# Corner sums of keys and values on VectorE, one transpose of the summed keys on TensorE, values copied by ScalarE, row maximum negated in place

## The diff under test

VectorE adds corner pairs for keys and values in one operation, and sums the two halves into a new buffer KV for keys and values, on all 128 partitions. TensorE transposes the summed keys, two transposes for each group in place of eight products, and waits for the sum instead of the weighting. ScalarE copies the values from KV into their masked layout. The row maximum is negated by the reduction, and the separate multiplication goes. Before KV is written anew, VectorE waits for the transposes and the copies of the group before.

```diff
+        self.KV = m.sb("KV", [P, 2, GATHERS, HD])
 # ScalarE, behind the four activations that make KM
                 last.then_inc(self.km_ready, 1)
+                if w >= VS:
+                    act.wait_ge(self.o_ready, w - VS + 1)
+                for p2 in range(2):
+                    r = slice(p2 * Q, (p2 + 1) * Q)
+                    last = act.activation(self.vals[w % VS][r, p2, :, 0:HD], self.KV[r, 1, :, :], ACT.Copy)
+                last.then_inc(self.vals_ready, 1)
 # TensorE
-                pe.wait_ge(self.kv_ready, v + 1)
+                pe.wait_ge(self.vals_ready, v + 1)
...
-                pe.wait_ge(self.samples_used, w + 1)
+                pe.wait_ge(self.kv_ready, w + 1)
                 for p in range(2):
-                    for corner in range(CORNERS):
-                        mm = pe.matmul(self.kt_ps[:, p * P:(p + 1) * P], self.M[:, corner, 0, p * 2 * HEADS:(p + 1) * 2 * HEADS, :].rearrange("p n d -> p (n d)"), ident[:, :],
-                                       start=corner == 0, stop=corner == CORNERS - 1)
+                    mm = pe.transpose(self.kt_ps[:, p * P:(p + 1) * P], self.KV[:, 0, p * 2 * HEADS:(p + 1) * 2 * HEADS, :].rearrange("p n d -> p (n d)"), ident[:, :])
                 mm.then_inc(self.ktps_ready, 1)
 # VectorE
-                dve.tensor_reduce(self.mx[:, :], S[...], AX.X, ALU.max).then_inc(self.max_ready, 1)
-                dve.wait_ge(self.max_ready, u + 1)
-                dve.tensor_scalar(self.mx[:, :], self.mx[:, :], -1.0, None, ALU.mult).then_inc(self.s_ready, 1)
+                dve.tensor_reduce(self.mx[:, :], S[...], AX.X, ALU.max, negate=True).then_inc(self.s_ready, 1)
...
-                dve.tensor_tensor(M[:, 0:2, 1, :, :], M[:, 0:2, 1, :, :], M[:, 2:4, 1, :, :], ALU.add).then_inc(self.summed, 1)
+                dve.tensor_tensor(M[:, 0:2, :, :, :], M[:, 0:2, :, :, :], M[:, 2:4, :, :, :], ALU.add).then_inc(self.summed, 1)
                 dve.wait_ge(self.summed, w + 1)
-                for p2 in range(2):
-                    r = slice(p2 * Q, (p2 + 1) * Q)
-                    last = dve.tensor_tensor(self.vals[w % VS][r, p2, :, 0:HD], M[r, 0, 1, :, :], M[r, 1, 1, :, :], ALU.add)
-                last.then_inc(self.kv_ready, 1)
+                if w:
+                    dve.wait_ge(self.ktps_ready, w)
+                    dve.wait_ge(self.vals_ready, w)
+                dve.tensor_tensor(self.KV[:, :, :, :], M[:, 0, :, :, :], M[:, 1, :, :, :], ALU.add).then_inc(self.kv_ready, 1)
```

More of the change, by code:

```diff
@@ L1197, in __init__ @@
         self.idx_loaded = [m.sem(f"idx_loaded{u}") for u in range(IS)]
-        (self.samples_used, self.summed, self.kv_ready, self.q_ready, self.qm_ready, self.ktps_ready, self.km_ready, self.dots_ready, self.dots_used,
-         self.max_ready, self.s_ready, self.e_ready, self.ptps_ready, self.pt_ready, self.o_ready, self.rec_ready, self.att_ready, self.atps_ready,
+        (self.samples_used, self.summed, self.kv_ready, self.vals_ready, self.q_ready, self.qm_ready, self.ktps_ready, self.km_ready, self.dots_ready, self.dots_used,
+         self.s_ready, self.e_ready, self.ptps_ready, self.pt_ready, self.o_ready, self.rec_ready, self.att_ready, self.atps_ready,
          self.at_ready, self.y_ready, self.y_used, self.x1_ready, self.wqs_ready, self.qb_summed, self.qb_ready, self.weights_ready) = (m.sem(n) for n in (
-             "samples_used", "summed", "kv_ready", "q_ready", "qm_ready", "ktps_ready", "km_ready", "dots_ready", "dots_used",
-             "max_ready", "s_ready", "e_ready", "ptps_ready", "pt_ready", "o_ready", "rec_ready", "att_ready", "atps_ready",
+             "samples_used", "summed", "kv_ready", "vals_ready", "q_ready", "qm_ready", "ktps_ready", "km_ready", "dots_ready", "dots_used",
+             "s_ready", "e_ready", "ptps_ready", "pt_ready", "o_ready", "rec_ready", "att_ready", "atps_ready",
              "at_ready", "y_ready", "y_used", "x1_ready", "wqs_ready", "qb_summed", "qb_ready", "weights_ready"))
@@ L1420, in vector @@
                 dve.wait_ge(self.dots_used, u + 1)
-                dve.tensor_reduce(self.mx[:, :], S[:, :, :, :, :].rearrange("p b h a k -> p (b h a) k"), AX.X, ALU.max).then_inc(self.max_ready, 1)
-                dve.wait_ge(self.max_ready, u + 1)
-                dve.tensor_scalar(self.mx[:, :], self.mx[:, :], -1.0, None, ALU.mult).then_inc(self.s_ready, 1)
+                dve.tensor_reduce(self.mx[:, :], S[:, :, :, :, :].rearrange("p b h a k -> p (b h a) k"), AX.X, ALU.max, negate=True).then_inc(self.s_ready, 1)
             pace.upto(n + .125)
```

## What the kernel has to compute

```python
# _grid_sample_zeros: four corners, weighted and summed
return g(y0, x0) * (wy0 * wx0) + g(y0, x1) * (wy0 * wx1) + g(y1, x0) * (wy1 * wx0) + g(y1, x1) * (wy1 * wx1)
...
k_sel = _grid_sample_zeros(k, grid)
v_sel = _grid_sample_zeros(v, grid)
dots = jnp.einsum('wnqd,wnkd->wnqk', q, kw) * SCALE
dots = dots + bias.transpose(2, 0, 1)[None]
attn = jax.nn.softmax(dots, axis=-1)
out = jnp.einsum('wnqk,wnkd->wnqd', attn, vw)
...
x = x + _L0(_gn(x))   # sampled window attention
x = x + _L1(_gn(x))   # 3x3 convolution
x = x + _L2(_gn(x))   # 8x8 DCT, round, clip
x = x + _L3(_gn(x))   # strip pooling, 1x1 product, strip filters
```

## Baseline

| what | value |
|---|---|
| median of three executions | 24102.25 us |
| span of the profiled execution | 24065.0 us |
| busy: TensorE products, VectorE, ScalarE, GpSimd | 18870.9, 15711.4, 11124.5, 16034.7 us |
| the products that turn the keys (line 1370), busy | 2841.2 us |
| negation of the row maximum (line 1423), two instances in the timeline | 0.21 and 0.17 us |
| one step of a group in the timeline near 10000 us, DVE line 1431 to the next | 24.59 us (10011.34 to 10035.93) |

### Its profile

How to read it: one execution, slowest core, us unless ns; L and a number is a source line. 1 busy time by engine, 2 the same in 40 slices (tenths; PEclk the granted TensorE clock), 3 DMA queues, 4 the chain that set the end, 5 groups by cost and what they waited for, 6 DMA issues and landing times. The chain is left out here.

```text
span 24065.0 us, 327089 instructions
## 1 busy us (share of the span) xinstructions
PE 18870.9 (78%) x113280; PEld 15515.5 (64%) x113280; DVE 15711.4 (65%) x28819; ACT 11124.5 (46%) x28782; POOL 16034.7 (67%) x16420
## 2 busy tenths in 40 slices
PE   5567567898778977798778987789777897768878
PEld 3456446787567765776657875677656776557756
DVE  7656567755777567765777657775677655565563
ACT  1334545444454544544444454544445444454542
POOL 1777777766777667766677676776677766777700
PEclk8778778999889988899889998899888998888999
DMA  7346354666647764576646676477655765445767
GB/s 210 76 114 187 112 143 120 207 200 202 156 128 229 214 174 128 172 228 198 181 126 193 210 213 157 124 214 207 191 137 145 232 196 161 121 113 161 209 187 229
DMA packets 2223736, 4153.52 MB, mean 173 GB/s; under 512 B 552816, under 2 KB 1471856, under 8 KB 2086896
## 3 DMA queue, kind: packets, MB, share of 16 engines
q1 hardware_dynamic: 1689776, 3055.54, 42.5%
q0 software_dynamic: 524288, 1074.79, 17.5%
q10 hardware_dynamic: 8000, 2.06, 0.1%
HBM read 2707.29 MB, written 1423.44 MB: 172 GB/s over the span
## 5 line engine op out<-in xcount | busy, mean ns | idle before, releaser
L1252 POOL DMA_INDIRECT at_G<-table,at_idxg x16384 | 15936.1, 973 | 6681.0 <-issue 4836.4
L1308 ACT ACTIVATE at_E<-at_S,at_mx 128x64 f32<-128x64 f32 x16384 | 4053.2, 334 | 1340.5 <-DVE at_mx L1423 1327.2
L1370 PE MATMUL kc_attention<-kc_ident,at_M 128*128 128x128 f32 x16384 | 2841.2, 345 | 1688.3 <-DVE at_M L1431 1687.8
L1458 DVE SCALAR_TENSOR_TENSOR at_x<-kc_attention,kc_pb,at_x 128x256 f32<-128x256 f32 x1024 | 495.1, 484 | 5270.7 <-PE kc_attention L1393 5045.1
L1370 PEld LDWEIGHTS kc_attention<-kc_ident,at_M 128*128 128x128 f32 x16384 | 2661.9, 254 | 1857.2 <-DVE at_M L1431 1735.0
L1362 PE MATMUL kc_attention<-at_vals,at_PT 128*128 128x68 f32 x16384 | 2307.7, 300 | 822.5 <-DVE at_S L1415 471.3
L1431 DVE TENSOR_TENSOR at_M<-at_G,kc_attention 128x2048 f32<-128x2048 f32 x1024 | 2333.9, 2279 | 874.6 <-DMA at_G<-table,at_idxg 801.2
L1314 ACT ACTIVATE at_KM<-kc_attention,kc_headmask 128x256 f32<-128x256 f32 x4096 | 1600.7, 473 | 2779.9 <-PE kc_attention L1370 2774.5
L1362 PEld LDWEIGHTS kc_attention<-at_vals,at_PT 128*128 128x128 f32 x16384 | 2227.5, 217 | 993.2 <-issue 491.0
L1385 PE MATMUL kc_attention<-at_KM,at_Qm 128*128 128x256 f32 x8192 | 2257.4, 425 | 297.8 <-ACT at_KM L1314 296.5
L1280 ACT ACTIVATE at_Qm<-kc_attention,at_qb 64x256 f32<-64x256 f32 x2048 | 958.6, 468 | 3307.3 <-PE kc_attention L1335 3294.2
(11 more groups left out here) (232 smaller groups left out, 28263.1 us busy)
## 6 DMA issues: line engine op xcount, KB each, us to landing
table<-tb_T SPq DMA_DIRECT2D x2048, 256.0 KB, 3.1
pl_mt<-pool_matrices SPq DMA_DIRECT2D x512, 596.0 KB
at_G<-table,at_idxg POOLq DMA_INDIRECT x16384
cv_xr<-x_padded SPq DMA_DIRECT2D x256, 640.0 KB
st_x<-in_x SPq DMA_DIRECT2D x256, 512.0 KB, 8.8
tb_x<-in_x SPq DMA_DIRECT2D x256, 512.0 KB, 6.2
at_x<-in_x SPq DMA_DIRECT2D x256, 512.0 KB
x_padded<-at_x SPq DMA_DIRECT2D x256, 512.0 KB, 5.7
```

What stands on the lines that cost most here:

```text
L1252: pool.indirect_dma_start(self.G[n % 2][:, i, :, :].rearrange("p a c -> p (a c)"), None, entries, bass.IndirectOffsetOnAxis(ap=self.idxg[n ...
L1308: last = act.activation(self.E[:, p, h, p2, :], self.S[:, p, h, p2, :], ACT.Exp, bias=self.mx[:, i:i + 1])
L1370: mm = pe.matmul(self.kt_ps[:, p * P:(p + 1) * P], self.M[:, corner, 0, p * 2 * HEADS:(p + 1) * 2 * HEADS, :].rearrange("p n d -> p (n d)" ...
```

## Measured

The edit cost 1.8% of the run time.

The changed kernel takes 24558.37 us (median of four, 24524.92 to 24575.64) against 24106.92 us before (median of four): a ratio of 1.0185, 95% interval 1.0163 to 1.0207. It is slower by 1.85%, about 450 us, or 0.44 us for each of the 1024 groups. The profiled execution has a span of 24573.6 us at a mean granted clock of 0.824 (before: 24065.0 us, 0.874).

A forecast was written before the change was run, and what follows sets the result against it. A VectorE-TensorE ring was taken to bound the loop at 22.1 us a group, above GpSimd's 20.3 us floor. A net 0.7 us over 815 groups, 570 us, gave 23530 us, between 23050 and 24150.

The forecast's parts named there:

- The loop bound by a ring of VectorE and TensorE: In the group loop, VectorE stands 5.0 us a group until TensorE has formed the projected output, queued behind keys and scores.
- The work that TensorE loses, 2.4 us a group: On TensorE, 16 instructions of 168 ns go and two transposes of about 134 ns come, 2.4 us a group less.
- the 134 taken from a denser stream: On TensorE, each of the two added transposes was taken to last about 134 ns.
- Where TensorE comes late, it keeps nearly all: In groups where TensorE is late rather than waiting for the weighting, nearly all of the 2.4 us is gained.
- a gain of 0.7 us a group: Over the 815 groups between 3200 and 21200 us, 0.7 us a group net of VectorE's 0.15, 570 us.
- The wait for the sums: TensorE's transposes wait about 1.9 us and woven-in work later; groups already waiting for the weighting lose most of 2.4 us.
- VectorE's 0.15 us a group more: On VectorE, a longer first add, one second add instead of two, and no negation: some 0.15 us more a group.
- The prediction's own terms: VectorE's first add 687 ns to 1.22 us, second from two of 422 ns to one of about 687, negation about 0.2 us.
- The way to the other side: Woven-in VectorE work delays keys, TensorE's clock nears 0.78; scores 0.4 us later, about 24400 us; chance of slower 0.17.
- the floor that GpSimd sets: GpSimd's gathers, busy plus issue, take 20.3 us a group, so nothing in the loop can gain more than 1.6 us.

## Review

### Why the prediction was wrong

**Main cause.** The work taken from TensorE stood where it held up little, and the change paid for its removal three times. With the key products alone replaced by two transposes that waited for no sum, the spread keys (KM) were complete 1.61 us earlier in a group, yet the kernel took 24194.76 us, 0.43% more than before. That 0.43% is the first price, a lower clock: TensorE was left emptier, and an instruction of the scores took 508 ns in place of 425. With seven unused products added behind the two transposes it took 426 ns, and the kernel 24061.86 us, level with before. The second price is the work moved to VectorE and ScalarE, 0.62% by itself (24243.15 us). The third is the later wait for the summed keys, about 0.7% (24363.94 us without it, 24558.37 us with it), by which the scores start at 7.95 in place of 7.46 us after the weighting. The first two together cost 1.14% when they were run without that wait, about the sum of the two alone; the third is the rest of the 1.85%, and none of the three is clearly the largest. In the change itself no run isolates the clock: with eight unused products ahead of its wait it took 24502.02 us, with four behind its transposes 24579.08 us, neither to be told from 24558.37 us.

**The loop bound by a ring of VectorE and TensorE: right as far as the wait shows.** VectorE's wait for the projected output stayed at 5 us a group (5.0 before, 5.25 after).

**The work that TensorE loses, 2.4 us a group: right in size.** The key products fell from 2185.1 us in 815 groups to 453.8 us in 795, from 2.68 to 0.57 us a group, 2.1 us less. A transpose took 285 ns in place of the 134 taken from a denser stream.

**"Where TensorE comes late, it keeps nearly all": the step that failed.** From this came a gain of 0.7 us a group, 570 us in all. It took busy time for time on the path. In the kernel's order of TensorE's instructions the transposes of the normalized output stand ahead of the scores, and they wait for VectorE. With two transposes in place of the key products and no later wait, so with keys ready 1.61 us earlier (KM complete 4.02 us after the weighting in place of 5.63 before), the scores started only 0.36 us earlier, and TensorE's idle time in front of the output's transposes rose from 955.8 to 2612.7 us. Even with the clock restored by seven unused products, earlier keys moved the time by -0.1%, an interval of -0.24% to +0.04%. The scores then ended 0.20 us earlier, but VectorE waited longer for gathered entries in front of the next weighting (1096.0 us in all, 801.2 before), and that started only 0.02 us earlier. The gain was not there.

**The wait for the sums: right that it costs, wrong that only some groups feel it.** In the change the keys are turned at 3.91 us after the weighting, where they were at 3.80, so on average all of the saving went into the wait.

**VectorE's 0.15 us a group more: near, in part by luck.** The first sum took 1.221 us (1.22 estimated), the second 692 ns. The prediction's own terms (0.53 more for the first sum, 0.16 less for the second, 0.2 less for the negation) add up to 0.18, not 0.15, which is about 180 us in 1024 groups. VectorE's and ScalarE's part alone cost 143 us (24243.15 less 24099.69). Not all of that need be VectorE's path: the gathers became longer too, by 0.33 us a group, which the prediction did not have, and no run divides the 143 us between the sums, ScalarE's copies and the gathers.

**The way to the other side: two of the three prices were named there, at a chance of 0.17 for slower.** The prediction named a lower clock and later keys, with scores 0.4 us later and 24400 us. The scores started 0.34 us later, but took longer themselves, 2.52 in place of 2.16 us, at a granted clock in them of 0.75 in place of 0.88, so that they ended 0.70 us later. The trace of before already showed 0.78 where TensorE was 63% busy. The Trainium skill ("TensorE: Matmul & The Clock Gate", section "What's actually happening") says that the engine's clock is gated by how busy it has been. The traces agree: both levels, 2.4 and 1.2 GHz, occur in each of them, and the scores of a group took about 1.9 us wholly at the higher one and 3.6 to 3.7 us at the lower.

### What to carry to other kernels

Before a saving on an engine is counted, find what stands ahead of the next critical instruction in that engine's own order, and what that waits for: the saving stops there. On TensorE, work taken from a place ahead of critical products can make them slower (508 in place of 425 ns an instruction here), so price the products behind it at the clock that the profile shows for stretches as empty as the new one; and the mean clock is not enough, as what counts is the clock in the critical products (with eight unused products in the changed kernel, a span clock of 0.876 went with 0.82 in the scores). Moving a sum from TensorE to VectorE also moves the wait to the end of the sum, which cost about 0.7% here.

### What was not expected of the hardware

VectorE's wider sums make GpSimd's gathers longer: 993 ns in the mean with VectorE's and ScalarE's part alone, 973 before. Most gathers take 0.94 to 0.95 us; in the timeline of the changed kernel the one that starts during the first sum takes 1.40 us, while the one already under way when the sum begins takes 0.95:

```profile
12055.57 0.95 POOL L1253 DMA_INDIRECT at_G<-table,at_idxg  x1 [0.30 <-issue]
12056.17 1.22 DVE L1438 TENSOR_TENSOR at_M<-at_M 128x1024 f32<-128x1024 f32 x1
12056.82 1.40 POOL L1253 DMA_INDIRECT at_G<-table,at_idxg  x1 [0.31 <-issue]
12057.43 0.69 DVE L1443 TENSOR_TENSOR at_KV<-at_M 128x512 f32<-128x512 f32 x1
12058.52 0.95 POOL L1253 DMA_INDIRECT at_G<-table,at_idxg  x1 [0.30 <-issue]
```

Over the whole trace, 885 of the 1038 gathers that start during the first sum take over 1.0 us (1.48 us in the mean), but only 51 of the 517 that were under way when it began (0.97), and only 115 of the 1789 that overlap the bias addition (line 1420), which reads one operand from PSUM. The Trainium skill ("SBUF — State Buffer", section "Who interferes with whom") says that a VectorE instruction with two inputs in SBUF contends with a GpSimd instruction that reads SBUF, and one with a single such input does not; the counts agree. A gather's 20 ns make 0.33 us a group, and with them the floor that GpSimd sets rose from 20.3 to about 20.6 us. In the first image, whose steps lie near that floor, a step grew from 20.81 to 21.07 us with VectorE's and ScalarE's part alone. That the gathers cause this step's growth is not shown: it was read from the traces, and no run isolates it.
